# A two-layer transformer kernel: the norm between two stages moved into the six-layer block, the last gate features computed first, and VectorE's program as a loop over two tiles

### What does this kernel compute?

```
x, c0, c1: x is 2 x 2048 x 128 in float32
for layer 0:
    x  = x + gate * delta_attention(x)              # 16 heads, chunks of 64
    h  = layernorm(x) * gain + add                  # gain, add from c0: the "feed" norm
    for i in range(6): # window 32, 16 heads of 64
        h = attn_layer(shift_tokens(h)) + h         # qkv, unit length, rotary, local softmax, Wo
        h = ffn_layer(shift_tokens(h)) + h          # layernorm, W1: 2 x 341, a * gelu(gate), W2
    x  = x + gate * h
for layer 1:
    x  = x + ... linear attention and its feed forward
    same local block with 2 layers, 8 heads, window 64
    x  = x + gate * h
```

### What was edited?

The separate norm stage goes. In the six-layer block VectorE forms statistics and roots of the first batch before its loop, ScalarE scales, VectorE multiplies and adds, and SyncE stores pair by pair; the second batch is done in the first pass (statistics at tiles 2 to 5, the scaling on ScalarE and the products on GpSimd at tiles 7 to 13). SyncE loads the scales and two rotary tiles ahead of the rows, and loads the weights of the feed forward at tile 1. The memsets move from VectorE to GpSimd. TensorE makes the last gate features first, ScalarE applies Gelu to them first, and VectorE forms their products ahead of the deviations; TensorE then waits for the products of the last features and for all three Gelus. The sum of variance and epsilon moves from VectorE to GpSimd. VectorE's program is 12 unrolled tiles, a loop over two tiles, and a tail.

```diff
-def feed_stage(nc, name, xr, mods, layer, z, x_rows):
...
+        def two_tile_bodies(eng, emit):
+
+            for T in range(12):
+                for hf in range(2):
+                    emit(0, T, hf)
+            with eng.Fori(6, HL * NP // 2) as turn:
+                for r in range(2):
+                    for hf in range(2):
+                        emit(0, Tile(turn, r), hf)
             for T in range(TAIL):
                 for hf in range(2):
                     emit(HL, T, hf)
...
+                load_scales(0)
+                for T in range(2):
+                    load_rotation(T)
+                if feed is not None:
+                    store_feed(0, 0)
+                    store_feed(0, 1)
                 bodies(sp, emit)
...
                         if hf == 0 and parity(T) == TO_UP % 2:
                             wait(pe, S["fact_done"], gated)
+                            wait(pe, S["gelu_done"], groups_(k, T - TO_UP, 3))
+                            pe.sem_inc(S["pe_turn"], 1)
...
-                        for made, which in [(("gate_ps", ((1, 0), (1, 1))), ("gate_ps", ((1, 2), (0, 2))), ("up_ps", ((0, 0), (0, 1))))[n] for n in parts]:
+                        for made, which in [(("gate_ps", ((1, 2), (0, 2))), ("gate_ps", ((1, 0), (1, 1))), ("up_ps", ((0, 0), (0, 1))))[n] for n in parts]:
...
-                        for c, (c0, cn) in enumerate(CH):
-                            act.wait_ge(S["gate_ps"], groups_(k, t0, 2, 1 + c // 2))
+                        for c in (2, 0, 1):
+                            cn = CH[c][1]
+                            act.wait_ge(S["gate_ps"], groups_(k, t0, 2, 1 if c == 2 else 2))
...
+                def feed_normalised(b, j):
+
+                    act.wait_ge(S[f"feed_root{b}"], 1)
+                    for t in (2 * j, 2 * j + 1):
+                        last = nc.scalar.activation(x[:, b * NP + t, :], xr_in[:, b * NP + t, :], ACT.Identity, bias=lf_bias[:, b, t:t + 1], scale=lf_scale[:, b, t:t + 1])
+                    last.then_inc(S["feed_normed"], 1)
...
+                def feed_statistics(b, t0, n):
+
+                    for t in range(t0, t0 + n):
+                        feed_step(nc.vector.bn_stats(lf_stats[:, t, :], xr_in[:, b * NP + t, :]), settle=(t == t0 + n - 1))
+                    for t in range(t0, t0 + n):
+                        feed_step(nc.vector.bn_aggr(lf_mv[:, t, :], lf_stats[:, t, :]), settle=(t == t0 + n - 1))
...
+                if feed is not None:
+                    feed_statistics(0, 0, NP)
+                    feed_roots(0)
+                    dve.wait_ge(S["feed_root0"], 1)
+                    for j in range(NP // 2):
+                        feed_modulated(j)
...
-                        nc.vector.tensor_tensor(f_x[:, :], f_x[:, :], mean_var[:, :, 1], ALU.add).then_inc(S["var_done"], 1)
...
+                def gated_last_features(k, T):
...
+                        dve.wait_ge(S["gelu_done"], groups_(k, t0, 3, 1))
+                        gated_products(k, t0, 2).then_inc(S["fact_done"], 1)
...
-                    elif T % 2 == TO_UP % 2:
+                        feed_late(k, T)
+                    elif parity(T) == TO_UP % 2:
+                        gated_last_features(k, T)
                         deviations(k, T)
                         gated(k, T)
...
-                bodies(dve, emit)
+                two_tile_bodies(dve, emit)
...
-        feed_stage(nc, "feed0", xr, mods, 0, z, x_rows)
```

More of the change, by code:

```diff
@@ L1163, in local_block_stage @@
         minus_one = sb("minus_one", [128, 2])
+        ln_eps = sb("ln_eps", [128, 2])
+        after_stats = sb("after_stats", [128, 2])
         f_in = sb("f_in", [128, 2, 128])
@@ L1216, in local_block_stage @@
         CONSTS = 16 * 6
-        ZEROED = 8
+        ZEROED = 9
         HEAD_START = 128
+        if feed is not None:
+            xr_in, feed_add, feed_gain = feed
+            lf_stats, lf_mv = sb("lf_stats", [128, NP, 6]), sb("lf_mv", [128, NP, 2])
+            lf_var, lf_half, lf_tmp = (sb(n, [128, NP]) for n in ("lf_var", "lf_half", "lf_tmp"))
+            lf_scale, lf_bias = sb("lf_scale", [128, 2, NP]), sb("lf_bias", [128, 2, NP])
+        FEED_STATS, FEED_ROOT = 2, 6
+        FEED_PAIRS = {7: (0,), 8: (1,), 9: (2,), 10: (3,), 11: (4,), 12: (5,), 13: (6, 7)}
+        FEED_STORES = {9: (0,), 10: (1,), 11: (2,), 12: (3,), 13: (4,), 14: (5,), 15: (6, 7)}
         if finish is not None:
@@ L1291, in tile_of @@
         def tile_of(k, t):
+            if isinstance(t, Tile):
+                return (t.turn * 2 + (t.step + 2 * NP)) % (2 * NP)
             return (k % 2) * NP + t if t >= 0 else ((k + 1) % 2) * NP + (NP + t)
@@ L1311, in bodies @@
                         emit(k, T, hf)
+            for T in range(TAIL):
+                for hf in range(2):
+                    emit(HL, T, hf)
+        def two_tile_bodies(eng, emit):
[4 more added lines that the diff above has]
+                for r in range(2):
+                    for hf in range(2):
+                        emit(0, Tile(turn, r), hf)
             for T in range(TAIL):
@@ L1354, in _, with store_feed, fed_tile @@
                 sp.sem_inc(S["new_stored"], HEAD_START)
+                fed = [S["fed_even"], S["fed_odd"]]
+                def store_feed(b, j):
+                    r = b * (NP * 128 + 1) + 256 * j + 1
+                    rows = x_rows[r:r + 256, :].rearrange("(t p) d -> p t d", p=128)
+                    mine = x[:, b * NP + 2 * j:b * NP + 2 * j + 2, :]
+                    if b == 0:
+                        sp.wait_ge(S["feed_ready0"], j + 1)
+                        sp.dma_start(rows, mine).then_inc(fed[j % 2], 16)
+                    else:
+                        wait(sp, S["fed_late"], 16 * j)
+                        sp.wait_ge(S["feed_ready1"], j + 1)
+                        sp.dma_start(rows, mine).then_inc(S["fed_late"], 16)
+                def fed_tile(k, T):
+                    if feed is None or not live(k, T):
+                        return
+                    if not isinstance(k, int):
+                        if T == 0:
+                            sp.wait_ge(S["fed_late"], 128)
+                    elif k == 0:
+                        j = T // 2
+                        if T % 2 == 0:
+                            sp.wait_ge(fed[j % 2], 16 * (j // 2 + 1))
+                            if j + 2 < NP // 2:
+                                store_feed(0, j + 2)
+                        for j in FEED_STORES.get(T, ()):
+                            store_feed(1, j)
                 def load_tile(k, T):
@@ L1360, in load_tile @@
                         r = row_of(k, T)
+                        fed_tile(k, T)
                         if live(k, T - 2):
@@ L1368, in load_tile @@
                         sp.dma_start(x_in[:, par, 64:128], x_rows[ds(r, 128), 64:128]).then_inc(xin_in[par], 16)
-                        wait(sp, S["rot_done"], tiles_(k, T - 2))
-                        sp.dma_start(rot_base[:, par, :], tables[f"rot{W}"][T * 128:T * 128 + 128, :]).then_inc(rot_in[par], 16)
+                        if not (first_of_all(k) and T < 2):
+                            wait(sp, S["rot_done"], tiles_(k, T - 2))
+                            load_rotation(T)
                 def load_scales(k):
@@ L1487, in store_result, with first_of_all, load_rotation @@
                             sp.dma_start(out[b].rearrange("(t p) d -> p t d", p=128)[:, t:t + 2, :], x_pair).then_inc(S["out_stored"], 16)
+                def first_of_all(k):
+                    return isinstance(k, int) and k == 0
+                def load_rotation(T):
+                    par = T % 2
+                    sp.dma_start(rot_base[:, par, :], tables[f"rot{W}"][T * 128:T * 128 + 128, :]).then_inc(rot_in[par], 16)
                 def emit(k, T, hf):
@@ L1492, in emit @@
                         load_tile(k, T)
-                        if T == 1 and more:
+                        if T == 1 and more and not first_of_all(k):
                             load_scales(k)
@@ L1498, in emit @@
                         store_mid(k, T)
-                        if T == 4 and more:
+                        if T == 1 and first_of_all(k):
+                            load_output_weights(k)
+                            load_up(k)
+                            load_down(k)
+                        if T == 4 and more and not first_of_all(k):
                             load_output_weights(k)
@@ L1504, in emit @@
                             store_group(k, T)
-                        if T == 8 and more:
+                        if T == 8 and more and not first_of_all(k):
                             load_up(k)
-                        if T == 9 and more:
+                        if T == 9 and more and not first_of_all(k):
                             load_down(k)
                         store_result(k, T - 1)
+                load_scales(0)
+                for T in range(2):
+                    load_rotation(T)
```

(86 more changed lines are left out.)

23 lines of the change are left out of this document (14 added, 9 removed).

### Where does the old version spend its time?

The page is one execution under the profiler, slowest core; times in us unless marked ns, Lnnn a source line. Parts: engine busy times, 40 slices in busy tenths (PEclk is TensorE's granted clock), DMA queues, the critical chain, the costliest instruction groups (busy, mean ns, idle before and its releaser), DMA issues. The chain is left out here.

```text
span 4991.6 us, 220095 instructions
## 1 busy us (share of the span) xinstructions
PE 4492.8 (90%) x82384; PEld 3380.6 (68%) x82384; DVE 3948.9 (79%) x8177; ACT 3171.7 (64%) x6718; POOL 2750.8 (55%) x3947
## 2 busy tenths in 40 slices
PE   3568949999999999999999999999999686999997
PEld 3556726777777777777777777777777464666666
DVE  6985567888888888888888888888887666777775
ACT  2004526777777777777777777777776444777776
POOL 0012126666666676666666666766665335555555
PEclk7988969999999999999999999999999688999999
DMA  2001134555555555555555555555554003444443
GB/s 78 1 1 33 41 83 123 142 140 143 142 137 143 137 144 132 153 134 151 135 149 137 149 134 147 138 148 134 146 139 114 16 9 93 118 116 117 115 119 93
DMA packets 705051, 564.46 MB, mean 113 GB/s; under 512 B 223620, under 2 KB 629992, under 8 KB 704136
## 3 DMA queue, kind: packets, MB, share of 16 engines
q1 hardware_dynamic: 691208, 537.36, 40.7%
q10 hardware_dynamic: 13312, 22.02, 1.4%
HBM read 359.38 MB, written 200.02 MB: 112 GB/s over the span
## 5 line engine op out<-in xcount | busy, mean ns | idle before, releaser
L2168 POOL TENSOR_TENSOR L_qk<-L_cos_part,L_sin_part 128x512 f32<-128x512 f32 x896 | 1129.6, 1275 | 94.4 <-DVE L_sin_part L2034 92.8
L1818 ACT ACTIVATE L_squares<-L_ps_q 128x512 f32<-128x512 f32 x896 | 535.2, 597 | 810.4 <-PE L_ps_q L1544 796.5
L1544 PE MATMUL L_ps_q<-L_w_qkv,L_xT 128*128 128x512 f32 x1792 | 981.7, 630 | 13.2 <-DVE L_sin_part L2034 10.3
L2159 POOL TENSOR_TENSOR L_qk<-L_qk,L_rnorm 128x1024 f32<-128x1024 f32 (+1 forms) x512 | 865.2, 1690 | 17.8 <-POOL L_rnorm L2142 0.5
L1580 PEld LDWEIGHTS L_ps_t<-L_ident,L_qk 128*128 128x128 f32 x3584 | 447.5, 141 | 479.2 <-issue 369.7
L2033 DVE TENSOR_TENSOR L_cos_part<-L_ps_q,L_rot 128x512 f32<-128x512 f32 x896 | 610.0, 681 | 40.9 <-POOL L_rot L2178 31.2
L2034 DVE TENSOR_TENSOR L_sin_part<-L_ps_q,L_rot 128x512 f32<-128x512 f32 x896 | 609.7, 680 | 0.0
L2035 DVE TENSOR_REDUCE L_sumsq<-L_squares 128x8 f32<-128x512 f32 x896 | 605.1, 675 | 0.0
L2136 POOL TENSOR_TENSOR L_nw_a<-L_rnorm 128x32 f32<-128x32 f32 (+1 forms) x256 | 60.0, 234 | 885.0 <-ACT L_rnorm L1848 885.0
L1580 PE MATMUL L_ps_t<-L_ident,L_qk 128*128 128x128 f32 x3584 | 541.2, 274 | 3.5 <-POOL L_qk L2159 3.1
L1829 ACT ACTIVATE L_qkT<-L_ps_t 128x512 f32<-128x512 f32 x896 | 530.1, 592 | 14.5 <-PE L_ps_t L1580 14.5
(11 more groups left out here) (296 smaller groups left out, 8928.3 us busy)
## 6 DMA issues: line engine op xcount, KB each, us to landing
L_val<-v_rows SPq DMA_DIRECT2D x896, 260.0 KB, 3.9
v_rows<-L_val SPq DMA_DIRECT2D x384, 260.0 KB, 2.1
v_rows<-L_val SPq DMA_DIRECT2D x512, 65.0 KB, 2.1
L_rot_base<-in_rot SPq DMA_DIRECT2D x256, 128.0 KB
v_rows<-L_val SPq DMA_DIRECT2D x128, 130.0 KB, 2.1
L_x_in<-x_rows SPq DMA_DIRECT2D x512, 32.0 KB, 1.7
mid_rows<-z SPq DMA_DIRECT2D x256, 64.0 KB, 1.6
L_f_in<-mid_rows SPq DMA_DIRECT2D x256, 64.0 KB, 2.0
```

What stands on the lines that cost most here:

```text
L1544: nc.tensor.matmul(ps_q[j % 2][:, :], xT[:, parity(t), :], w_qkv[:, 0:2, 256 * j:256 * j + 256], start=True, stop=True).then_inc(S["proj_p ...
L1818: nc.scalar.activation(squares[:, j % 2, :], ps_q[j % 2][:, :], ACT.Square).then_inc(S["sq_done"], 1)
L2159: nc.gpsimd.tensor_tensor(v, v, r, ALU.mult).then_inc(S["normed"], 1)
L2168: nc.gpsimd.tensor_tensor(qk[:, t % 2, h, s, :], cos_part[:, j % 2, :], sin_part[:, j % 2, :], ALU.add).then_inc(S["added"], 1)
```

### How long did it take before?

| | before |
|---|---|
| median of 3 runs | 4994.99 us |
| the profiled execution | 4993.34 us, span 4991.6 us |
| TensorE matmul busy | 4492.8 us (90%) |
| VectorE busy | 3948.9 us (79%) |
| ScalarE busy | 3171.7 us (64%) |
| GpSimd busy | 2750.8 us (55%) |
| 640 to 700 us: TensorE busy | 6.15 of 60 us, granted clock 0.51 |
| 700 to 3700 us (six-layer block): TensorE busy | 2952.86 of 3000 us, granted clock 1.00 |
| 4100 to 4975 us (two-layer block): TensorE busy | 767.80 of 875 us, granted clock 0.98 |

### Faster or slower?

The kernel now needs 0.78% less time.

The changed kernel took 4954.57 us (median of 4 runs, 4953.52 to 4955.57) against 4995.85 us before: ratio 0.9922, 95% interval 0.991 to 0.9935, 41 us faster. The profiled execution took 4955.57 us, its span 4953.8 us against 4991.6.

A forecast was written before the change was run, and what follows sets the result against it. It took as bounds a chain of VectorE work, stores and loads ahead of the six-layer block, and TensorE's waits inside the blocks. Sum: 4995 - 34 - 15 - 12 = 4934 us, stated as 4932; range 4900 to 5000 us.

The forecast's parts named there:

- the norm inside the block: Start of the six-layer block: first transpose near 660 us, 5.05 us wait removed, some 5 us given back; about -34 us net.
- One term of that estimate: Ahead of the block's first transpose: 7 us allowed for ScalarE's scaling, two VectorE operations, a store and a load.
- The two-tile loop: VectorE's program: most stalls are returns of the long loop, a short program returns cheaply; about -12 us over the block.
- the stronger rival: TensorE at 116 short-loop returns: 1.2 us each, 122 us on top, about 5056 us; slower was given 0.17.
- The last gate features first: Two-layer block: TensorE's 18.9 us wait for the hidden products should nearly go, -15 us; no gain in the six-layer block.

### Why was the prediction right in direction and range, and wrong in one step?

**The main cause: the norm inside the block.** The prediction gave the norm 34 us: half of the statistics still ahead of the first store, the rest hidden in the first tiles, and the rotary scales loaded early. With the norm put back as a stage of its own the kernel took 4986.4 us against 4954.6: 31.8 us of the 41 are lost. In the traces the first finished group of the block came at 816.3 us instead of 849.5, and in the run that undid it at 848.2; counted from the start of the norm, 28.6 us of the last difference are left. The timeline shows the chain that was cut: before, statistics, roots and modulation of all 32 tiles, eight stores and a barrier stood ahead of the block, and TensorE had only 6 us of work in the 60 us from 640 us on; after, the first tile's rows pass through statistics of 16 tiles, one scaling, two products, a store and a load, and the first transpose is at 663.37 us (660 had been estimated). One term of that estimate was too small: 7 us were allowed from the roots to this transpose, and it took 12.6 (650.73 to 663.37). The first pair was ready at 652.61, but SyncE had the loads of the scales and rotary tiles ahead of the first store, which it issued at 656.09. So the early loads, which cut the wait of 5.05 us ahead of the next projections to 0.50, cost some 3.5 us before it; no run put them behind the store.

**The two-tile loop: right mechanism, part of the gain lost again.** The prediction took 12 us, on the ground that VectorE's stalls were returns of the long loop and that a short loop returns cheaply, as TensorE's does. With the long loop put back alone the kernel took 4962.4 us, 7.8 us more. VectorE's stalls without a releaser, 21.5 us in 2000 before, are gone with the short loop and 17.7 us are back with the long one, so the stronger rival, 1.2 us at each of 116 returns and 5056 us, was wrong: 116 returns cost no stall that the trace shows. The size holds for the returns. Take as the time of a pair the time from VectorE's residual addition for one group of two tiles to the next, and its median over the six-layer block: the ten pairs in which the long loop returned took 14.2 us more than ten medians before the change, and the same ten 1.4 us more after it. What was missed is a gap of 0.2 us once a turn between VectorE's reciprocal and the product behind it (12.9 us in 2000), which the changed kernel has and three other builds with the same short loop do not. With the norm put back, a pair runs the same program without the gap and takes 32.47 us instead of 32.53, so the gap goes with some 6 us over the block. Why it comes and goes was not tried. The Trainium skill's "Runtime: NRT & Kernel Launch", section "Instruction fetch mechanics", says that a taken branch to a target outside the two pages held at the time must wait for a fetch; the traces agree in that the stalls of about 2.2 us came with a program unrolled for 16 tiles and went with one of two tiles, and the main instruction queue moved 3.62 MB before and 2.89 MB after. Whether the short program lies in that memory whole, no run here shows.

**The last gate features first: this step failed.** The prediction took the 18.9 us that TensorE waited for the hidden products in the two-layer block as 15 us of gain, and counted nothing in the six-layer block. The wait did go (1.9 us left), but the time did not follow: TensorE's wait ahead of the next transpose of input rows grew from 15.3 to 31.9 us, and the block took 729.5 us after and 728.2 before. Both waits were ends of one chain on ScalarE, which in the timeline of one group runs without a pause from the table load ahead of the Gelus (4376.67 us) to the end of the next query and key copy (4383.70), and TensorE's transpose starts at 4383.80; removing the first wait only lets TensorE reach the second sooner. With the old order put back whole the waits changed places again (19.1 and 18.1 us).

In the six-layer block the step has the wrong sign. With only the order on TensorE and ScalarE put back the kernel took 4938.0 us, 16.6 us less than the changed kernel, and its six-layer block 13.5 us less. The first group of TensorE's gate work holds two gate blocks in the old order and one in the new; ScalarE's second Gelu must then wait for TensorE's second group and starts 0.44 us after the first instead of 0.36, and the three take 1.28 us instead of 1.18. That 0.10 us lies on the chain that TensorE waits for after each pair of tiles, 96 times: 10 us. The traces without VectorE's gap show the same 0.10 us: a pair took 32.47 us in the new order (with the norm put back) and 32.37 in the old. That ScalarE's queue sets the pace there was shown in two ways: moving one ScalarE copy of 0.49 us behind the query and key copies shortened the six-layer block by 13.0 us without removing work, and taking TensorE's added wait away, behind which its weighted values had started 0.21 us later, changed nothing (4940.4 against 4938.0 us). The rest of the 16.6 us is not the order's: the changed kernel's pair takes 32.53 us, and these 0.06 us, some 6 us over the block, go with VectorE's gap, which is absent in two builds with the old order and in one with the new. That the gap causes them was read from the traces; no run altered it alone.

A second price on the same chain was not in the prediction at all: ScalarE's logarithm of the variance, now with the epsilon as its bias, takes 0.280 us instead of 0.187 in each group. No run undid it. The Trainium skill's "ScalarE: Activation LUTs", section "What ACT_TABLE_LOAD costs", puts about 93 ns on each per-partition operand of an activation; the traces agree with 0.093 us.

**The sum.** The prediction said 4932 us (61 to 63 us gained, range 4900 to 5000); 41 us were measured. Undone one at a time, 34 from the norm stands as 32, 12 from the loop as 8, 15 from the gates as a loss of 16. These add to 24 of the 41. The traces show where some of the other 17 are: undoing the loop alone gave up the returns' worth (some 14 us) but was rid of the gap as well, and the loss put down to the gate order holds the gap too. Another part is in no term of the prediction: with the old order and no gap a pair takes 32.37 us, before the change 32.43, some 6 us over the six-layer block. VectorE's early products are not the reason, since 32.37 was also measured without them; the sum of variance and epsilon, moved away from VectorE, may be, but no run undid it. The point forecast missed by 23 us, and the failed step is most of it: 15 us of gain were promised, and 10 us of loss came, 16 with the gap. That the time still fell well inside the range is due to its width of 100 us.

### What carries over to other kernels?

A wait that a profile shows on the busiest engine is worth its length only if the next thing that engine needs is not tied to the same chain; before pricing it, follow the engine that releases it to its next hand-over, and see whether that engine ever pauses in between. When an engine runs such an unbroken chain (here ScalarE, two table loads and 14 activations), its own tenths of a microsecond decide: splitting a producer's group so that the second consumer step waits 0.08 us can cost 10 us where a gain of 15 was expected. Work of a whole stage that only the first tile's rows must wait for belongs inside the next stage's pipeline.

### What did the runs show that was not expected?

- The busiest engine by share did not set the pace. TensorE is busy almost without a gap in the six-layer block (2952.86 of 3000 us before), and 0.49 us of ScalarE work moved in its queue still gave 13 us. TensorE's weight loads wait for ScalarE's query and key copies there (67.9 us in 2000 before, 87.3 after). These waits show where the two engines meet, but not the price: they were 96.1 us with the gate order undone whole, in a block 17.3 us shorter.
- An added wait on TensorE with an instruction of its own made the next matmuls start 0.85 us after the group ahead instead of 0.64: 0.21 us in most pairs, which cost no time here since ScalarE was awaited behind it.
- A 0.2 us gap of VectorE, once a turn, stood ahead of the attention output in the changed kernel (12.9 us in 2000) and with the copy moved, ahead of the probabilities with the gate order undone whole (12.9 us), and nowhere with only part of it undone or with the norm put back. Ahead of the attention output it went with 0.06 us more a pair, some 6 us over the block; ahead of the probabilities with none (32.37 us with and without). Differences of about 5 us between builds of this kernel should be read with that in mind.
